# Transposing the attention probabilities by DMA instead of on TensorE, with new PSUM banks and a new order of each round

**Profiler page.** One profiled execution on the slowest core, in us unless ns is written; L12 is line 12 of the kernel. 1 busy time (PEld: TensorE's weight loads), 2 busy tenths in 40 slices (PEclk: granted clock), 3 DMA queues, 4 the chain that ended last, 5 costly groups with the idle time before them and its releaser, 6 DMA issues.

```text
span 2261.5 us, 43549 instructions
## 1 busy us (share of the span) xinstructions
PE 2058.9 (91%) x15590; PEld 1257.2 (56%) x15590; DVE 1365.9 (60%) x2409; ACT 1195.7 (53%) x2878; POOL 1103.0 (49%) x863
## 2 busy tenths in 40 slices
PE   7898988988998998998998866999999999999990
PEld 5566666666666666666666643444444444444440
DVE  5557577677677667767757764554555455545544
ACT  6765665665665666566566532344434443444334
POOL 3454454454554454545445422555554555455522
PEclk9899999999999999999999977999999999999995
DMA  6121011011011101101101113677777777777739
GB/s 202 37 72 46 27 35 53 19 37 47 19 52 33 35 35 33 38 32 33 51 19 33 42 34 131 169 200 177 173 171 203 173 173 173 205 171 171 176 42 315
DMA packets 114600, 219.74 MB, mean 97 GB/s; under 512 B 14576, under 2 KB 37104, under 8 KB 114544
## 3 DMA queue, kind: packets, MB, share of 16 engines
q1 hardware_dynamic: 85600, 148.73, 18.9%
q0 software_dynamic: 28944, 70.27, 16.8%
HBM read 158.67 MB, written 60.29 MB: 97 GB/s over the span
## 4 chain that ended last, share of the span: by engine, by line
PE 70%; DVE 14%; issue 7%; ACT 6%; POOL 1%; DMA 1%; DVEq 0%; ACTq 0%; SPq 0%; POOLq 0%
PE bank L474 46%; PE bank L784 11%; PE bank L538 4%; ACT arena_p L859 3%; PE bank L550 3%; PE bank L773 3%; DVE s_max L1118 2%; PE bank L512 2%; DVE stage L1285 2%; DVE x L1165 2%; PE bank L668 1%; DVE stage L1287 1%; ACT arena_wo L1078 1%; POOL arena_p L1533 1%; DVE code L1291 1%
## 5 line engine op out<-in xcount | busy, mean ns | idle before, releaser
L474 PE MATMUL bank<-arena_v,arena_wo 128*128 128x512 f16 x2304 | 502.5, 379 | 0.7 <-PE bank L675 0.7
L1533 POOL TENSOR_TENSOR arena_p<-arena_p,s_rden 128x1024 f32<-128x1024 f32 x128 | 246.0, 1922 | 428.7 <-DVE s_rden L1126 428.7
L474 PE MATMUL bank<-xt,arena_wo 128*128 128x256 f16 x3072 | 378.9, 283 | 3.8 <-DVE arena_wo L1088 3.7
L474 PEld LDWEIGHTS bank<-arena_v,arena_wo 128*128 128x128 f16 x2304 | 225.4, 98 | 273.1 <-PE bank L675 1.5
L1633 POOL DMA_INDIRECT acc_rows<-arena_wo,cur_to x128 | 202.1, 1579 | 310.0 <-ACT arena_wo L1058 278.7
L859 ACT ACTIVATE arena_p<-bank,s_neg 128x256 f32<-128x256 f32 x512 | 235.4, 472 | 204.1 <-DVE s_neg L1121 204.1
L474 PEld LDWEIGHTS bank<-xt,arena_wo 128*128 128x128 f16 x3072 | 301.0, 101 | 75.1 <-issue 30.0
L1088 DVE SCALAR_TENSOR_TENSOR arena_wo<-stage,arena_wo 128x3072 f16<-128x3072 f32 (+2 forms) x74 | 182.3, 2465 | 183.8 <-ACT arena_wo L931 169.0
L784 PE MATMUL bank<-arena_wo 128*128 128x512 f16 x1152 | 264.2, 379 | 0.7 <-DVE arena_wo L1475 0.7
L1088 DVE SCALAR_TENSOR_TENSOR arena_v<-bank,arena_v 128x512 f16<-128x512 f32 x192 | 129.5, 688 | 194.9 <-ACT arena_v L869 104.1
L1627 POOL DMA_INDIRECT arena_p<-x_rows,cur_from x128 | 216.9, 1695 | 56.4 <-issue 29.3
(11 more groups left out here) (159 smaller groups left out, 3051.8 us busy)
## 6 DMA issues: line engine op xcount, KB each, us to landing
stage<-wguT SPq DMA_DIRECT2D x32, 1536.0 KB
stage<-wdnT SPq DMA_DIRECT2D x32, 768.0 KB
xt<-xT SPq DMA_DIRECT2D x16, 512.0 KB, 4.0
xr<-x_rows SPq DMA_DIRECT2D x16, 512.0 KB, 4.0
stage<-ctxT SPq DMA_DIRECT2D x16, 512.0 KB, 4.6
x_rows<-x SPq DMA_DIRECT2D x16, 512.0 KB, 2.8
acc_rows<-x SPq DMA_DIRECT2D x16, 512.0 KB, 3.7
arena_wo<-acc_rows SPq DMA_DIRECT2D x8, 1024.0 KB, 10.8
```

The lines of the kernel that those rows point to most:

```text
L474: mm = pe.matmul(out_ap, lhs(a, i), rhs(c, i), start=(n == 0 and i == 0), stop=(n == 2 and i == chunks - 1))
L1533: gp.tensor_tensor(rows, rows, s_rden[:, j % 2, :].unsqueeze(2).to_broadcast([P, 4, S]), ALU.mult)\
```

**Old kernel.**

| what | us |
|---|---|
| time, median of 3 (2257.19 to 2261.5) | 2258.69 |
| time of the profiled execution | 2261.5 |
| its span in the trace | 2261.5 |
| PE busy over the span | 2058.9 (91%) |
| PE busy in 150 to 600 us (first stage) | 416.09 of 450 |
| DVE, ACT, POOL busy in 150 to 600 us | 306.36, 284.33, 226.86 |
| granted PE clock in 150 to 600 us | 0.97 |
| DMA share in 150 to 600 us | 0.11 |
| PE busy in 1250 to 1350 us (the last rounds of the first stage) | 78.85 of 100, clock 0.83 |
| PE busy in 1350 to 2200 us (mostly experts) | 826.31 of 850 |
| one round: from the first x1 transpose at 622.76 to the same one eight rounds later at 1279.03 | 656.27 / 8 = 82.0 |

**Computes.**

```python
x = _layernorm(x + _L0_attn_ref(x, Wq, bq, Wk, bk, Wv, bv, Wo, bo))      # 16 batches of 256 tokens, 16 heads of 64
x = _layernorm(x + _L0_xattn_ref(ctx, ctx, x, mask, Wv, Wk, Wq, Wo, bo))  # one head of 64 on a context of 256
x = _layernorm(x + _L0_ffn_ref(x, gate_weight, gate_up_proj, down_proj))  # 32 experts, 8 of them for each token

def _L0_attn_ref(y, ...):
    att = softmax(einsum('bhqd,bhkd->bhqk', q, k) / 8)
    out = einsum('bhqk,bhkd->bhqd', att, v)
    return einsum('bne,de->bnd', out, Wo) + bo
```

**Modification.** The eight PE transposes of a pair and the two reads out of PSUM go. ACT and DVE now split the normalised probabilities where they stand in SBUF, into `p16`, and SP issues one DMA transpose for both heads and both halves of the pair (128 x 2048 f16, 512 KB). The weighing comes one step later (five steps behind the pair's projection, four before). The two banks that the transposes used, and the rest, are given out anew, so that the steps that took turns in `ps_x` have three banks. `probs` and `pT` stay two pairs deep, and so is `p16`. The whole cross-attention of a batch now stands in one round, and its routing in the round after. The mask is no longer scaled on POOL, but within the DVE instruction that applies it. The special order of the last rounds and their filling products (`keep_warm`) are gone; the staging places of the setup weights change, and the load of the first expert's weights moves from round 1 to round 16.

```diff
-        pT = arena_p[:, 2048:4096].bitcast(F16).rearrange("p (b s h n) -> p b s h n", b=2, s=2, h=2)
+        p16 = stage[:, 0, 0:2048].bitcast(F16).rearrange("p (b s n) -> p b s n", b=2, s=2)
+        pT = arena_p[:, 2048:4096].bitcast(F16).rearrange("p (b s c n) -> p b s c n", b=2, s=2, n=P)
...
-        ps_t = bank[4:6]
-        ps_o = bank[6]
-        ps_x = bank[7]
-        ps_gate = bank[7][:, 0:TT * NX].rearrange("p (t e) -> p t e", t=TT)
-        ps_pos = bank[7][:, 0:TT * NX]
-        ps_slot = bank[1][0:LOW, :].rearrange("p (e h) -> p e h", e=NX)
+        ps_o = bank[4]
+        ps_a, ps_b, ps_c = bank[5:8]
+        ps_wo = (ps_b, ps_c)
+        ps_x1 = ps_x2 = (ps_a, ps_b)
+        ps_kv = ps_t2 = ps_out2 = ps_a
+        ps_q2 = ps_s2 = ps_o2 = ps_c
...
     SP
+            def turn(b, j):
+                low, used = count(b, EC, j + 1), count(b, EC, j - 1)
...
+                sp.wait_ge(pl_done, low)
+                past(sp, pv_mm, used)
+                sp.dma_start_transpose(pT[:, j % 2].rearrange("p s c n -> p (s c) n"),
+                                       p16[:, j % 2].rearrange("p s n -> p (s n)")).then_inc(ld_pt[j % 2], 16)
...
     PE
-            def turn(b, j):
-                pe.wait_ge(p_done, count(b, EC, j + 1))
-                past(pe, pt_lo, count(b, 2 * EC, 2 * j))
-                for h in range(2):
-                    for c in range(2):
-                        for t in range(TT):
-                            mm = pe.transpose(ps_t[h][:, c * S + t * P:c * S + (t + 1) * P],
-                                              probs[:, j % 2, h, t, c * P:(c + 1) * P], ident[:, :])
-                    mm.then_inc(t_mm, 1)
...
             def weigh(b, j):
-                pe.wait_ge(pt_lo, count(b, 2 * EC, 2 * j + 2))
+                pe.wait_ge(ld_pt[j % 2], turned(b, j))
...
             def turn_x1(b, t, ...):
                 pe.wait_ge(x1_done, count(b, TT, t + 1))
-                elif t == 0 and head:
-                    pe.wait_ge(v_lo, count(b + 1, 4, 4))
-                elif t and route:
-                    pe.wait_ge(rt, count(b - 1, RT, POS_READ))
+                if route:
+                    pe.wait_ge(x2t_lo, count(b - 1, TT, t + 1))
...
     ACT
-            def turned_hi(b, j):
-                past(act, pv_mm, count(b, EC, j - 1))
-                for h in range(2):
-                    act.wait_ge(t_mm, count(b, 2 * EC, 2 * j + h + 1))
-                    nc.scalar.activation(pT[:, j % 2, 0, h, :], ps_t[h][:, :], ACT.Copy,
-                                         scale=P_SCALE).then_inc(pt_hi, 1)
+            def probs_hi(b, j):
+                if not (isinstance(b, int) and b == 0 and j < 2):
+                    act.wait_ge(ld_pt[j % 2], turned(b, j - 2))
+                act.wait_ge(p_done, count(b, EC, j + 1))
+                nc.scalar.activation(p16[:, j % 2, 0, :], probs[:, j % 2].rearrange("p h q k -> p (h q k)"), ACT.Copy,
+                                     scale=P_SCALE).then_inc(ph_done, 1)
...
     DVE
-            def turned_lo(b, j):
-                for h in range(2):
-                    dve.wait_ge(pt_hi, count(b, 2 * EC, 2 * j + h + 1))
-                    low(pT[:, j % 2, 1, h, :], ps_t[h][:, :], pT[:, j % 2, 0, h, :], P_SCALE).then_inc(pt_lo, 1)
+            def probs_lo(b, j):
+                dve.wait_ge(ph_done, count(b, EC, j + 1))
+                low(p16[:, j % 2, 1, :], probs[:, j % 2].rearrange("p h q k -> p (h q k)"), p16[:, j % 2, 0, :], P_SCALE)\
+                    .then_inc(pl_done, 1)
...
     PE, the order of a round: of its eight steps the first two and the last
+                pair(scores, -2)
+                pair(weigh, -5)
+                if cross:
+                    turn_x1(u, 0, route)
+                    turn_x1(u, 1, route)
+                if route:
+                    gate(f)
+                if head:
+                    qk_pair(b, 0)
+                    values(b, 0)
+
+                pair(scores, -1)
+                pair(weigh, -4)
+                if head:
+                    qk_pair(b, 1)
+                if cross:
+                    ctx_kv(u)
+                    cross_q(u, route)
...
+                pair(scores, 5)
+                pair(weigh, 2)
+                if head:
+                    values(b, 3)
+                    qk_pair(b, 7)
+                if cross:
+                    turn_x2(u, 0, tail)
+                    turn_x2(u, 1, tail)
                 if route:
+                    fill_slots(f, tail)
```

More of the change, by code:

```diff
@@ L312, in piece_loaded, with turned, rounds @@
         def piece_loaded(n):
-            return 16 * (n // 4 + {X3: 5, XO: 2}.get(n, 1))
-        def rounds(eng, work):
+            return 16 * {X3: 5, XO: 2}.get(n, 1)
+        def turned(b, j):
+            return 16 * count(b, EC // 2, j // 2 + 1)
+        def rounds(eng, work, apart=0):
             work(0, True, False, False, False)
@@ L325, in rounds @@
             work(3, True, True, True, True)
-            with eng.Fori(4, B) as r:
+            with eng.Fori(4, B - apart) as r:
+                work(r, True, True, True, True)
+            for r in range(B - apart, B):
                 work(r, True, True, True, True)
@@ L401, in load_expert, with work @@
                              wdnT[e].rearrange("(c p) n -> p c n", p=P)).then_inc(ld_w[place], 16)
[L403 to L407, removed]
-                if tail:
-                    t = r - 1
+            def work(r, head, tail, cross, route):
+                t, u, f = r - 1, r - 2, r - 3
+                pair = pairs(r, head, tail)
+                pair(turn, -3)
+                if head and not (isinstance(r, int) and r == B - 1):
+                    sp.wait_ge(xt_hi, count(r, 1, 1))
+                    sp.wait_ge(xt_lo, count(r, 1, 1))
+                    sp.dma_start(xt32[:, :, :], xT[:, cols(r + 1)].rearrange("(c p) n -> p c n", p=P)).then_inc(ld_x, 16)
+                pair(turn, -2)
+                if tail:
+                    past(sp, ln1, count(t, 7))
+                    sp.dma_start(xr[:, :, :], rows_of(x_rows, t)).then_inc(ld_row, 16)
+                pair(turn, -1)
+                if route:
+                    sp.wait_ge(rt, count(f, RT, SHARED))
+                    sp.dma_start(rows_of(x2_rows[:, D:D + NX], f), w32[:, :, :]).then_inc(st_w, 16)
+                if isinstance(r, int) and r == B:
+                    for k in range(2):
+                        sp.wait_ge(ld_pt[k], turned(B - 1, EC - 2 + k))
+                    load_expert(0, 0)
+                pair(turn, 0)
+                if isinstance(r, int) and r == 0:
+                    o_rows(O0)
+                if tail:
@@ L429, in work @@
-                if isinstance(r, int) and r == 1:
-                    load_expert(0, 0)
-                if isinstance(r, int) and r == B:
+                pair(turn, 1)
+                if isinstance(r, int) and r == 0:
+                    o_rows(O1)
+                    cross_weights()
+                if tail:
+                    past(sp, s2_dve, count(t - 1, 3, 1))
+                    sp.dma_start(mask_i[:, :, :], rows_of(mask, t)).then_inc(ld_mask, 16)
+                pair(turn, 2)
+                pair(turn, 3)
@@ L432, in work @@
+                pair(turn, 4)
+                if cross:
+                    sp.wait_ge(x2_done, count(u, TT, TT))
+                    sp.dma_start(rows_of(x2_rows[:, 0:D], u), x2[:, :, :]).then_inc(st_x2, 16)
+                    sp.dma_start(rows_of(acc_rows, u), x2[:, :, :]).then_inc(st_x2, 16)
+                if isinstance(r, int) and r == B + 1:
                     sp.wait_ge(ew_lo_gu, 1)
@@ L434, in work @@
                     load_expert(1, 0)
-            rounds(sp, work)
+            rounds(sp, work, 1)
             sp.wait_ge(slot_mm, B)
@@ L521, in values @@
                     pe.wait_ge(w_split_lo, (V0, V1)[half] + 1)
[L522 to L527, removed]
+                past(pe, v_lo, count(b, 4, g))
                 split_mm(ps_v[:, :],
@@ L581, in turn_x1, with ctx_kv @@
                 for c in range(DC):
-                    mm = pe.transpose(into[:, c * P:(c + 1) * P], x1[:, t, c * P:(c + 1) * P], ident[:, :])
+                    mm = pe.transpose(ps_x1[t][:, c * P:(c + 1) * P], x1[:, t, c * P:(c + 1) * P], ident[:, :])
                 mm.then_inc(x1t_mm, 1)
-            def ctx_kv(b, last=False):
+            def ctx_kv(b):
                 pe.wait_ge(ct_lo, count(b, 1, 1))
[L587 to L592, removed]
+                pe.wait_ge(x1t_lo, count(b, TT, 1))
+                if isinstance(b, int) and b == 0:
+                    pe.wait_ge(w_split_lo, SETUP)
+                split_mm(ps_kv[:, 0:S], lambda a, i: wx[:, a, i, XK],
@@ new lines, in work @@
+                pair(scores, 0)
+                pair(weigh, -3)
+                if head:
+                    qk_pair(b, 2)
+                if route:
+                    positions(f)
+                if cross:
```

(260 more changed lines are left out.)

444 lines of the change are left out of this document (136 added, 308 removed).

**Outcome.** The edit saved 3.7% of the run time.

| | time, us (median) | ratio to before, 95% interval |
|---|---|---|
| before, beside the changed kernel | 2260.1 | |
| changed | 2175.9 | 0.9627 [0.9612, 0.9642] |

The account below looks back on a forecast made before the run. The prediction took PE to bound the first stage, busy 416 of 450 us. It summed 2259 - 124 (transposes) - 63 (order and banks) + 24 (new waits) + 25 (drain) = 2121 us and predicted 2120, range 2060 to 2200.

Parts of the forecast that it names:

- PE bounds the first stage: First stage: PE is the limiting engine, busy 416 of 450 us at a clock of 0.97, next DVE with 306.
- all 124 us of the transposes: PE, first stage: removing 1024 f32 transposes saves about 0.97 us for each of 128 pairs, 124 us, all on the path.
- 63 us of waits and slow products: PE's waits and one slow projection group, 7.5 us a round: order and banks remove 60% over 14 rounds, 63 us.
- 24 us of new waits: Rounds of the changed kernel: some new waits add 1.5 us a round, 24 us in all.
- ACT and DVE gain and lose little: Two reads each, 0.60 us on ACT and 0.68 on DVE, become one of twice the length; both stay below PE.
- the DMA lands within twice the 4.0 us of a plain load: Transposing DMA of 512 KB: at up to twice a plain load's 4.0 us it fits the 8.7 us of a pair.
- The rival, a DMA far slower than a plain one: Transposing DMA at 12 us each sets the pace, 1.7 us a pair more, about 2500 us; chance of slower 0.14.
- the last rounds cost 25 us more: Drain: the last batch's cross-attention, then its routing, stand alone in two rounds without interleaving, adding 25 us.

**Why the prediction held in its range and failed in its largest step.**

The main cause: the new order of the rounds and the banks given out anew make a round shorter at the same work of PE, 75.8 us instead of 82.0; in that order the time that PE saves is worth almost nothing. With eight unread transposes a pair put back on PE, the changed kernel took 2178.3 us, still 81 us below the kernel before (2259.5 beside it) at about the same work of PE. So 81 of the 84 us come without any saving of PE's time. Turned round, the transposing DMA alone, in the old order and banks, made the kernel 14 us slower (2273.2 against 2259.1), and the new order and banks with the same DMA took 2175.9, 97 us less.

Step by step:

- The prediction held that PE bounds the first stage, so that all 124 us of the transposes lie on the path. This is the step that failed. With the transposes put back on PE in the changed kernel, unread but of the same 1.09 us, the time rose by 2.4 us, from 2175.9 to 2178.3; in the old order with the DMA the same addition cost 43.7 us, about a third of the 124. PE was busy 93% of the first stage of the kernel before, yet the round was set by waits at a few places, for DVE there and for ACT, POOL and DVE in the changed kernel. With less work between these places PE reached them sooner and waited longer: in the changed kernel its idle time per round was 2.5 us with the added transposes and 8.8 without, each as (800 - busy) / 800 of the round.
- It held that the order and the banks remove 63 us of waits and slow products, and that 24 us of new waits come. The way was right, the size was not. At about equal work of PE, the old order with its real transposes has 6.0 us of idle time a round and 76.0 us busy; the new one with the unread transposes has 2.5 and 73.3 (773.83 of 800 us, a round of 75.77). So 3.5 us of idle time went, and 2.8 us of busy time with it, as the granted clock went from 0.96 to 1.00. The sum is the 6.3 us by which that round is shorter, not the 3 us that the two terms made.
- It held that ACT and DVE gain and lose little. Right: 1.07 us for two of 0.60, and 1.22 for two of 0.68.
- It held that the DMA lands within twice the 4.0 us of a plain load. Right: 4.3 us. In the changed kernel PE never waits for it. In the old order, with one step less to land in, such waits of PE were 1.16 and 1.00 us a round. The rival, a DMA far slower than a plain one, did not come about. Its price would need the DMAs to run one after another, too: with buffers two pairs deep, two of 12 us side by side would be 6 us a pair, below the 10.3 of the round before.
- It held that the last rounds cost 25 us more. They cost 9.4 us.

That the time fell inside the range of 2060 to 2200 us is luck in part, because two errors met. The transposes, put at 124 us, brought 2.4. Order and banks, with the new waits and the last rounds, were put at 63 - 24 - 25 = 14 us and brought 81. The forecast of 2120 us was 56 us too low.

What is shown is the joint effect of order and banks. One part of the banks, the transposes of x1 (the result of the self-attention layer) in the two freed banks while the order stayed, made the kernel 15.5 us slower than the DMA alone: PE's wait of 5.57 us before those transposes went, but 3.76 us came before the routing's positions (where each token goes in the list of its expert), and the wait before the cross query rose from 3.21 to 4.13. The rest wasn't separated: the order with the old banks, the weighing one step later, and the mask off POOL are all inside the 81 and the 97 us. The 97 also hold what the DMA costs in the old order: with the unread transposes the old order with the DMA took 2316.9 us, 58 more than the kernel before at about the same work of PE. PE waits for the DMA there for 9.7 of 800 us, by estimate 1.0 us a round or 16 us in all; where the rest of this cost comes from stays open. The new order with the real transposes on PE was not run either, and two of its banks are free only because the transposes left them. The added transposes stand for PE's time only; they read no probabilities, and ACT and DVE don't read them.

DVE's list is one of the chains that hold the changed kernel: with the low half of the third block of values moved ahead of a normalisation and the moments, PE's wait of 2.89 us and the slow group behind it went, and the time fell from 2175.9 to 2143.8 us.

**What to carry to other kernels.**

An engine that is busy 93% can still be paced by others: before counting removed work as gained time, put the same amount of empty work back in (or look for the few recurring waits), and see whether the time moves. Fewer instructions between two waits made a longer wait here, and the slower clock behind it took a part of what was saved. Two freed banks alone brought nothing here; they came to pay, as far as is shown, together with an order that puts the slow chains of the other engines away from where their results are needed.

**What the runs showed of the hardware.**

- The transposing DMA. 128 x 2048 f16 from SBUF to SBUF landed in 4.3 us (median of 128), plain DMAs of 512 KB in 3.5 to 4.5, although the packets under 512 B of the whole kernel rose from 14,576 to 280,816. The Trainium skill, Advanced Engine Details and Errata, section X-Bar Transpose (TRN2), says that transposing DMAs are as fast as regular ones; this trace agrees.
- More work on PE, a higher clock. With the unread transposes PE was granted 1.00 of 2.4 GHz over 800 us, without them 0.97; in the old order it was 0.96 with and 0.94 without. The slow groups stand behind the long waits, as the twelve value products of 4.19 us after 2.89 us of idleness, against 2.75. The wait alone doesn't decide it: behind the same wait of 2.89 us the group took 2.76 us in four of twelve rounds and up to 5.30 in others.
- POOL and DVE block one another. In the changed kernel POOL's normalisation takes 1.89 us in most places and 3.94 where it starts while DVE compares f16 one-hots:

```profile
615.98 0.22 DVE L1295 SCALAR_TENSOR_TENSOR low_neg<-place,bank 128x64 f16<-128x64 f32 x1
616.12 1.59 DVE L1297 SCALAR_TENSOR_TENSOR high_one<-place,sel 128x64 f16<-128x64 f32 x1
...
623.18 2.65 DVE L1303 TENSOR_TENSOR stage<-low_no,low_neg 128x2048 f16<-128x2048 f16 x1
```

```profile
608.64 1.89 POOL L1563 TENSOR_TENSOR arena_p<-arena_p,s_rden 128x1024 f32<-128x1024 f32 x1 [3.63 <-DVE s_rden L1144]
...
615.75 1.88 POOL L1563 TENSOR_TENSOR arena_p<-arena_p,s_rden 128x1024 f32<-128x1024 f32 x1
...
623.63 3.94 POOL L1563 TENSOR_TENSOR arena_p<-arena_p,s_rden 128x1024 f32<-128x1024 f32 x1
```

  The excess of 2.05 us is about the 2.2 us by which the two overlap (623.63 to 625.83). The other way round, DVE's 128x64 instruction at 616.12 ends at 617.71, just after POOL's of 615.75 to 617.63; it takes 1.59 us, where the shortest of its kind took 0.22. Not every pair does so: POOL's of 608.64 takes its usual 1.89 us while DVE splits k out of PSUM from 608.93 to 609.36. The Trainium skill, SBUF — State Buffer, section Terms, says that DVE and GpSimd take a shared pair of ports by a lock held for the full instruction, and that the loser blocks; the trace agrees with it here.
